# Softmax sums of a windowed attention, moved from matrix products with ones to a tree of additions on POOL with two transposes per batch

## The chip, the cores and the metric

The kernel runs on one core of a Trainium2 chip. The time of a run is the device time of that core in microseconds (us). Five engines work side by side, each through its own list of instructions in order, and wait for each other through semaphores: PE (TensorE, matrix products; its weight loads stand as PEld in the profile), DVE (VectorE), ACT (ScalarE), POOL (GpSimd) and SP (SyncE, which issues the DMAs here). Matrix products write to PSUM, which POOL does not touch in this kernel.

## The reference, cut to what matters

Thirty-two images of 56 x 56 positions with 32 channels go through two transformer blocks with windowed attention (7 x 7 windows, 4 heads of 8 channels, the second block with shifted windows and a mask), then through a linear attention and a mixture of experts. The part that the change touches is the softmax of the windowed attention:

```python
attn = jnp.einsum('bwhnd,bwhmd->bwhnm', q, k) * scale
if mask is not None:
    attn = attn + mask[None]
attn = jax.nn.softmax(attn, axis=-1)
out = jnp.einsum('bwhnm,bwhmd->bwhnd', attn, v)
```

A window has 49 queries and 49 keys per head. The kernel does not divide the exponentials before the product with v; it computes the unscaled product and the sum of the 49 exponentials of every query and head, and multiplies the product by the inverse of that sum afterwards.

## The kernel before, in words

An image lies in SBUF as four quarters of 14 rows, one on each group of 32 partitions, and is worked in two halves j = 0, 1. The windowed part of an image is a list of 93 steps, `window_steps` (L152), for the blocks t = 0, 1; the linear attention and the experts are a second list, `linear_steps` (L168). After the first image the two lists are merged: the window part of image i runs with the linear part of image i-1, and the tables `AFTER_PE`, `AFTER_ACT` and `AFTER_DVE` (L270 to L278) say for each engine how many linear steps follow each window step. POOL walks through the list by `AFTER_PE`, but its linear function is empty. The order on an engine is therefore fixed when the program is written; only the semaphores decide when it moves on.

The attention of a block t and a half j is a stretch of eleven steps `("scores", t, j, u)` and one `("tail", t, j)`. I call the four stretches of an image A (t=0, j=0), B (t=0, j=1), C (t=1, j=0) and D (t=1, j=1). A stretch has eight units u = 0 to 7. A unit holds two windows (49 queries each, at partitions 0 and 64 of 113) and for each query 8 x 49 scores (two window pairs, four heads). Its way through the engines:

- PE computes the scores of two units together (`scores_of_pair`, at u = 0, 2, 4, 6; products `wbank<-kbd,qs`).
- DVE takes the maximum (L1164) and subtracts it into one of four slots of `pr` (L1166).
- ACT takes the exponential in place one step later (L956, semaphore `p_ready`).
- PE transposes the 113 x 392 exponentials with four transposes another step later (L692), and ACT copies them to `pts` (L959, `pts_ready`).
- At steps 6 and 10 (`BATCH_STEPS`) PE works a batch of four units into one PSUM bank: 32 products of `pts` with the values `vbd`, and then 8 products of `pts` with `headone`, a matrix of zeros and ones, which put the sums of the exponentials into columns 256 to 451 of the same bank (`SUMS`, L707 to L711). Each product in 32-bit floats shows as two instructions in the trace, so 64 and 16.
- ACT turns the sums into their inverse by a logarithm and an exponential (`inverse_sums`, L918 to L923), and DVE multiplies (`normalise`, L1123, `ot`). `ot` goes to the projection (`proj`).

So an image has four stretches, 32 units and 8 batches. In the linear list a step `key` (28 of them) is two bf16 products and, at every odd number, a pair of products with `kf` that takes up two earlier keys; a step `query` is two bf16 products. ACT makes an exponential of each (`ex`) and DVE the features (`kf`, `qf`). POOL has little to do before the change: it spreads the keys of each half over the heads (`kbd`, L1038) and brings the loaded image into another order (`xt`, L1031).

## Time and profile before

| | us |
|---|---|
| median of three runs | 6669.53 (6665.19 to 6671.69) |
| the profiled execution, whole | 6661.23 |
| its span, first to last instruction | 6659.4 |
| PE busy | 6012.5 (90%) |
| DVE busy | 4612.6 (69%) |
| ACT busy | 3483.1 (52%) |
| POOL busy | 411.8 (6%) |
| mean granted TensorE clock | 0.975 of full |

The busy time of PE is modelled and pipelined; what a piece of work really takes on PE is read from one start to the next in the timeline. The first image has no linear work beside it (about the first 250 us of the span), and the linear part of the last image has no window work beside it; between these, 31 images run merged, one about every 201 to 205 us.

### The profile page before, as it was taken

The numbers are of one execution on the slowest core, as the hardware profiler recorded it, in microseconds if no ns is written. First come the engines' busy times: TensorE is split into PE (matmuls) and PEld (weight loads), VectorE is DVE, ScalarE is ACT, GpSimd is POOL, SyncE is SP. The second block draws the span as 40 slices with busy tenths as digits, with TensorE's granted clock in tenths as the row PEclk, the third lists the DMA queues.
The fourth block names the chain that finished last, engine by engine and source line by source line (L and its number), as shares of the span: only waits on it lengthen the run. The fifth ranks groups of instructions, "written<-read, shape, count | busy, mean of one in ns | idle before, by whom it ended". The sixth has DMA issues, their size and how long they took to land.

```text
span 6659.4 us, 137396 instructions
## 1 busy us (share of the span) xinstructions
PE 6012.5 (90%) x57524; PEld 3092.4 (46%) x57524; DVE 4612.6 (69%) x9656; ACT 3483.1 (52%) x6721; POOL 411.8 (6%) x164
## 2 busy tenths in 40 slices
PE   5899999998999999999999999999999899999996
PEld 3444444444444444444444444444444444444442
DVE  4577676677776776776776776767767767767775
ACT  2555555555555545555545555455555555555552
POOL 0000000000000000000000000000000000000000
PEclk8899999999999999999999999999999999999998
DMA  1000000000000000000000000000000000000000
GB/s 48 8 23 23 16 14 18 23 23 23 11 13 23 23 23 17 17 13 23 23 23 15 9 23 23 23 21 14 13 23 23 23 16 15 17 23 23 20 11 22
DMA packets 93112, 131.13 MB, mean 20 GB/s; under 512 B 22092, under 2 KB 75468, under 8 KB 91992
## 3 DMA queue, kind: packets, MB, share of 16 engines
q1 hardware_dynamic: 92504, 122.34, 7.4%
q8 instruction: 465, 7.62, 0.5%
q14 instruction: 143, 1.17, 0.1%
HBM read 19.48 MB, written 12.85 MB: 5 GB/s over the span
## 4 chain that ended last, share of the span: by engine, by line
PE 72%; DVE 19%; ACT 5%; issue 2%; DMA 0%; SPq 0%; DVEq 0%; ACTq 0%
PE lbank L597 36%; PE wbank L597 30%; PE wbank L692 6%; DVE pr L1166 2%; DVE mx L1164 2%; DVE qf L1245 2%; DVE vbd L1153 2%; DVE qf L1281 2%; ACT pts L959 1%; ACT xw L934 1%; DVE xl L1179 1%; DVE lrs L1198 1%; DVE lxparts L1202 1%; ACT lrs L984 1%; ACT lrs L986 1%
## 5 line engine op out<-in xcount | busy, mean ns | idle before, releaser
L1255 DVE TENSOR_TENSOR qf<-qf,lbank 128x392 f32<-128x392 f32 x1024 | 537.6, 559 | 403.6 <-PE lbank L597 394.3
L959 ACT ACTIVATE pts<-wbank 98x392 f32<-98x392 f32 x1024 | 508.7, 497 | 476.3 <-PE wbank L692 471.7
L989 ACT ACTIVATE ex<-lbank,cst 112x512 f32<-112x512 f32 x896 | 583.3, 685 | 327.5 <-PE lbank L597 327.4
L1038 POOL TENSOR_TENSOR kbd<-ks,cst 128x1568 f32<-128x1568 f32 x128 | 359.2, 2827 | 5991.0 <-DVE ks L1145 5991.0
L996 ACT ACTIVATE ex<-lbank,cst 128x392 f32<-128x392 f32 x1024 | 558.3, 586 | 322.0 <-PE lbank L597 322.0
L1164 DVE TENSOR_REDUCE mx<-wbank 113x8 f32<-113x392 f32 x1024 | 574.1, 561 | 213.2 <-PE wbank L597 207.3
L1231 DVE SCALAR_TENSOR_TENSOR kf<-ex,lbank 112x512 f32<-112x512 f32 x896 | 578.6, 684 | 197.1 <-ACT ex L989 195.4
L956 ACT ACTIVATE pr<-pr 113x392 f32<-113x392 f32 x1024 | 540.4, 528 | 307.4 <-DVE pr L1166 303.9
L597 PE MATMUL wbank<-xh,wts 128*128 128x392 f32 x1536 | 568.3, 510 | 101.2 <-DVE xh L1136 72.1
L692 PE MATMUL wbank<-cst,pr 113*98 113x113 f32 x4096 | 603.9, 270 | 45.4 <-ACT pts L959 44.6
L1245 DVE SCALAR_TENSOR_TENSOR qf<-ex,lbank 128x392 f32<-128x392 f32 x1024 | 528.1, 559 | 128.1 <-ACT ex L996 123.8
L1166 DVE TENSOR_TENSOR pr<-wbank,mx 113x392 f32<-113x392 f32 x1024 | 580.2, 567 | 35.3
L692 PEld LDWEIGHTS wbank<-cst,pr 113*98 113x98 f32 x4096 | 404.9, 129 | 384.2 <-ACT pts L959 199.9
L597 PE MATMUL wbank<-kbd,qs 32*49 32x196 f32 x8192 | 481.5, 338 | 47.8 <-DVE pr L1166 36.7
L597 PE MATMUL lbank<-lxparts,headsel 128*128 128x392 bf16 x2048 | 453.4, 333 | 55.7 <-DVE lxparts L1215 48.4
L970 ACT ACTIVATE hs<-wbank,bias 128x392 f32<-128x392 f32 x512 | 290.2, 588 | 370.6 <-PE wbank L597 350.2
L597 PE MATMUL lbank<-kf,xs 112*64 112x512 f32 x1792 | 483.3, 618 | 0.7 <-DVE kf L1231 0.7
L597 PEld LDWEIGHTS wbank<-xh,wts 128*128 128x128 f32 x1536 | 284.1, 193 | 329.8 <-DVE xh L1136 101.6
L940 ACT ACTIVATE rs<-wbank 128x392 f32<-128x392 f32 x256 | 123.5, 495 | 523.3 <-PE wbank L597 521.0
L597 PEld LDWEIGHTS wbank<-kbd,qs 32*49 32x49 f32 x8192 | 265.6, 120 | 280.0 <-DVE pr L1166 169.9
L597 PE MATMUL lbank<-qf,ms 128*64 128x392 f32 x2048 | 393.6, 505 | 1.6 <-DVE qf L1255 1.6
L597 PE MATMUL lbank<-xsa,wsa 128*128 128x392 bf16 x1024 | 341.1, 333 | 39.8 <-DVE qf L1245 38.9
(160 smaller groups left out, 9193.1 us busy)
## 6 DMA issues: line engine op xcount, KB each, us to landing
qf<-lxh SPq DMA_DIRECT2D x512, 98.0 KB, 2.2
xsa<-lxparts SPq DMA_DIRECT2D x512, 49.0 KB, 1.9
xin<-x_dram SPq DMA_DIRECT2D x32, 392.0 KB, 4.5
xsb<-lxparts SPq DMA_DIRECT2D x256, 49.0 KB, 1.9
out_dram<-yo SPq DMA_DIRECT2D x32, 392.0 KB, 3.2
qf<-weights_dram SPq DMA_DIRECT2D x1, 1600.0 KB, 6.3
qf<-consts_dram SPq DMA_DIRECT2D x1, 1536.0 KB, 10.6
cst<-consts_dram SPq DMA_DIRECT2D x1, 1434.0 KB, 7.4
```

The lines of the kernel that those rows point to most:

```text
L597: return nc.tensor.matmul(dst, lhsT, rhs, start=start, stop=stop)
L692: last = nc.tensor.transpose(bank[0:2 * WTOK, k * 128:k * 128 + PAIRQ], pr[:, (u - 2) % 4, k * 2 * WTOK:(k + 1) * 2 * WTOK], ident[0:PAIRQ ...
L956: nc.scalar.activation(pr[:, (u - 1) % 4, :], pr[:, (u - 1) % 4, :], ACT.Exp).then_inc(p_ready, 1)
L959: nc.scalar.activation(pts[:, (u - 2) % PTS_SLOTS, :, :, :].rearrange("p a b (m q) -> p (a b) m q", m=2), bank[0:2 * WTOK, :].rearrange("p ...
L989: nc.scalar.activation(ex[0:TILE, s[1] % 3, :], bank[0:TILE, :], ACT.Exp, bias=C("minus1", TILE)).then_inc(e_ready, 1)
L996: nc.scalar.activation(ex[:, u % 3, 0:HALF], bank[:, 0:HALF], ACT.Exp, bias=C("minus1")).then_inc(e_ready, 1)
L1038: nc.gpsimd.tensor_tensor(kbd[:, j, :, :, :], ks[:, j, :].rearrange("p (w q) -> p w q", q=WTOK).unsqueeze(2).broadcast_to(wide), C("headma ...
L1164: V.tensor_reduce(mx[:, u % 2, :], sc, AX_X, ALU.max).then_inc(mx_ready, 1)
L1166: V.tensor_tensor(pr[:, u % 4, :].rearrange("p (a k) -> p a k", k=WTOK), sc, mx[:, u % 2, :].unsqueeze(2).broadcast_to([PAIRQ, 2 * HEADS, ...
L1231: V.scalar_tensor_tensor(out=kf[:, k % 4, :], in0=ex[0:TILE, k % 3, :], scalar=1.0, in1=lbank[lplace[("zk", k)][0]][0:TILE, :], op0=ALU.mi ...
L1245: V.scalar_tensor_tensor(out=qf[:, u, :], in0=ex[:, u % 3, 0:HALF], scalar=1.0, in1=lbank[lplace[("zq", j, u)][0]][:, 0:HALF], op0=ALU.min ...
L1255: V.tensor_tensor(qf[:, u, :], qf[:, u, :], bank[:, 0:HALF], ALU.mult).then_inc(qn_ready, 1)
```

## The change

The products with `headone` go, with the constant itself and its setup. In their place POOL adds up the exponentials. At step `("scores", t, j, u)` for u = 1 to 8 it takes unit u-1 as soon as ACT has made its exponentials and its own previous unit is done (`zs_ready`): it adds keys 0 to 23 to keys 24 to 47, halves the 24 partial sums to 12, 6 and 3, adds the remaining three and key 48 with two small additions, and writes the sum of each query and head eight times side by side into `zb`, 32 columns for each of the four units of a batch. Each of these additions but one waits for the one before it through `zt_step`, since it reads what that one wrote. In the batch, PE waits for the fourth unit's `zs_ready` after its products with `vbd`, and transposes the 113 x 128 sums of the batch twice into the bank, where ACT reads them with a step of 64 columns instead of 49. DVE gets one more wait: before it overwrites a slot of `pr` it waits until POOL has summed the unit that lay there four units earlier. The three tables of the merged order are new throughout.

```diff
 BATCH_STEPS = (6, 10)
 PTS_SLOTS = 5
+PR_SLOTS = 4
 SUMS = 256
...
-AFTER_PE = (4, 1, 0, 1, 0, 2, 1, 0, 0, 3, 2, 2, 2, 1, 1, 2, 1, 0, 3, 1, 4, 2, 0, 3, 0, 2, 1, 3, 0, 0, 2, 2, 2, 4, 1,
+AFTER_PE = (7, 2, 0, 0, 0, 0, 0, 0, 0, 2, 2, 0, 3, 1, 1, 1, 1, 0, 1, 3, 1, 0, 4, 2, 2, 2, 1, 1, 0, 0, 2, 2, 3, 5, 0,
...
-        headone = sb("headone", [2 * WTOK, 2, CH])
...
+        zb = sb("zb", [PAIRQ, 2, 2, GROUPS * CH])
+        zt = sb("zt", [PAIRQ, 2 * HEADS, 24])
...
-                                           pts[:, (GROUPS * v + g) % PTS_SLOTS, pp, hp, m * WTOK:(m + 1) * WTOK], start=(hp, pp, m) == (0, 0, 0), stop=False)
-                        for hp in range(2):
-                            for g in range(GROUPS):
-                                last = mm(bank[32 * g:32 * g + 32, SUMS:SUMS + 4 * WTOK], headone[:, hp, :],
-                                          pts[:, (GROUPS * v + g) % PTS_SLOTS, :, hp, :], start=False, stop=hp == 1)
+                                           pts[:, (GROUPS * v + g) % PTS_SLOTS, pp, hp, m * WTOK:(m + 1) * WTOK], start=(hp, pp, m) == (0, 0, 0), stop=(hp, pp, m) == (1, 1, 1))
+                        pe.wait_ge(zs_ready, nth(n, 4 * UNITS, (2 * t + j) * UNITS + GROUPS * v + GROUPS - 1))
+                        for pp in range(2):
+                            last = nc.tensor.transpose(bank[:, SUMS + 128 * pp:SUMS + 128 * pp + PAIRQ], zb[:, v, pp, :], ident[0:PAIRQ, 0:PAIRQ])
                         last.then_inc(w_fill(("o", t, j, v)), 1)
...
-                nc.scalar.activation(rz[:, :], bank[:, SUMS:SUMS + 4 * WTOK], ACT.Ln).then_inc(lnz_ready, 1)
+                sums = bank[:, SUMS:SUMS + 256].rearrange("p (a m q) -> p a m q", a=2, m=2)[:, :, :, 0:WTOK]
+                nc.scalar.activation(rz[:, :].rearrange("p (a m q) -> p a m q", a=2, m=2), sums, ACT.Ln).then_inc(lnz_ready, 1)
...
+                elif s[0] == "scores" and 1 <= s[3] <= UNITS:
+
+                    _, t, j, u = s
+                    no = (2 * t + j) * UNITS + u - 1
+                    p = pr[:, (u - 1) % 4, :].rearrange("p (a k) -> p a k", k=WTOK)
+                    pool.wait_ge(p_ready, nth(n, 4 * UNITS, no))
+                    if no:
+                        pool.wait_ge(zs_ready, nth(n, 4 * UNITS, no - 1))
+                    elif n is not FIRST:
+                        pool.wait_ge(zs_ready, nth(n - 1, 4 * UNITS, 4 * UNITS - 1))
+                    nc.gpsimd.tensor_tensor(zt[:, :, 0:24], p[:, :, 0:24], p[:, :, 24:48], ALU.add).then_inc(zt_step, 1)
+                    width = 24
+                    for k, width in enumerate((12, 6, 3)):
+                        pool.wait_ge(zt_step, nth(n, 5 * 4 * UNITS, 5 * no + k))
+                        nc.gpsimd.tensor_tensor(zt[:, :, 0:width], zt[:, :, 0:width], zt[:, :, width:2 * width], ALU.add).then_inc(zt_step, 1)
+                    pool.wait_ge(zt_step, nth(n, 5 * 4 * UNITS, 5 * no + 3))
+                    nc.gpsimd.tensor_tensor(zt[:, :, 0], zt[:, :, 0], zt[:, :, 1], ALU.add)
+                    nc.gpsimd.tensor_tensor(zt[:, :, 2], zt[:, :, 2], p[:, :, WTOK - 1], ALU.add).then_inc(zt_step, 1)
+                    pool.wait_ge(zt_step, nth(n, 5 * 4 * UNITS, 5 * no + 4))
+                    v, g = (u - 1) // GROUPS, (u - 1) % GROUPS
+                    wide = [PAIRQ, 2, HEADS, DH]
+                    a, b = (zt[:, :, k].rearrange("p (a h) -> p a h", a=2).unsqueeze(3).broadcast_to(wide) for k in (0, 2))
+                    nc.gpsimd.tensor_tensor(zb[:, v, :, g * CH:(g + 1) * CH].rearrange("p a (h d) -> p a h d", d=DH), a, b, ALU.add).then_inc(zs_ready, 1)
...
+                        if no >= PR_SLOTS:
+                            dve.wait_ge(zs_ready, nth(n, 4 * UNITS, no - PR_SLOTS))
+                        elif n is not FIRST:
+                            dve.wait_ge(zs_ready, nth(n - 1, 4 * UNITS, no - PR_SLOTS + 4 * UNITS))
```

On POOL, the start of the program and the first image before the change: the reordering of the loaded image, the four spreadings of the keys, and then the next image.

```order
L1019 UNCONDITIONAL_BRANCH
L1031 ISA
L1031 TENSOR_TENSOR xt<-xin,cst 112x896
L1038 TENSOR_TENSOR kbd<-ks,cst 128x1568 x4
L1031 TENSOR_TENSOR xt<-xin,cst 112x896
```

And after the change, the same image up to the end of its first unit (`zt` holds the partial sums, `zb` the finished ones):

```order
L1033 TENSOR_TENSOR xt<-xin,cst 112x896
L1040 TENSOR_TENSOR kbd<-ks,cst 128x1568 x2
L1053 TENSOR_TENSOR zt<-pr 113x192
L1057 TENSOR_TENSOR zt<-zt 113x8x12
L1057 TENSOR_TENSOR zt<-zt 113x8x6
L1057 TENSOR_TENSOR zt<-zt 113x8x3
L1059 TENSOR_TENSOR zt<-zt 113x8
L1060 TENSOR_TENSOR zt<-zt,pr 113x8
L1065 TENSOR_TENSOR zb<-zt 113x2x32
```

The seven `zt` and `zb` rows come once for each of the 1024 units of a run.

On PE, before the change, the first batch of stretch B in the merged order, from the transposes of a unit (`cst,pr`) over the values and the ones to the next linear work (`xsa`, `xsb` with `wsa`, `wsb` are the query steps):

```order
L692 MATMUL wbank<-cst,pr 98x113 x4
L597 MATMUL wbank<-pts,vbd 32x49 x32
L597 MATMUL wbank<-pts,headone 32x196 x8
L692 MATMUL wbank<-cst,pr 98x113 x4
L597 MATMUL lbank<-xsa,wsa 128x392
L597 MATMUL lbank<-xsb,wsb 128x392
```

And after it, the same place (`kf,xs` is the last pair of the keys, `ubd,gs` the step `state`):

```order
L694 MATMUL wbank<-cst,pr 98x113 x4
L599 MATMUL wbank<-pts,vbd 32x49 x32
L712 MATMUL wbank<-cst,zb 128x113 x2
L694 MATMUL wbank<-cst,pr 98x113 x4
L599 MATMUL lbank<-kf,xs 64x512 x2
L694 MATMUL wbank<-cst,pr 98x113 x4
L599 MATMUL lbank<-ubd,gs 32x66 x16
L599 MATMUL lbank<-xsa,wsa 128x392
L599 MATMUL lbank<-xsb,wsb 128x392
```

The two transposes stand where the ones stood; the last keys and the state, which ran ahead of this batch, now follow it.

On ACT, before the change, the end of stretch A (its last copy `pts` and its sums `rz`) and the first exponential of B (`pr`), with the exponentials of the keys (`ex`) between:

```order
L959 ACTIVATE pts<-wbank 98x392
L989 ACTIVATE ex<-lbank,cst 112x512 x6
L921 ACTIVATE rz<-wbank 128x196
L923 ACTIVATE rz<-rz 128x196
L989 ACTIVATE ex<-lbank,cst 112x512
L956 ACTIVATE pr<-pr 113x392
```

And after it:

```order
L961 ACTIVATE pts<-wbank 98x392
L991 ACTIVATE ex<-lbank,cst 112x512 x2
L923 ACTIVATE rz<-wbank 128x196
L925 ACTIVATE rz<-rz 128x196
L991 ACTIVATE ex<-lbank,cst 112x512 x8
L958 ACTIVATE pr<-pr 113x392 x2
```

Eight exponentials of keys (16 to 23) now stand between the sums of A and the first exponential of B, where one stood before.

## Rows read from the trace of the kernel before

**Rows 1.** The page: span, engines, and the chain that ended last by engine

```profile
span 6659.4 us, 137396 instructions
PE 6012.5 (90%) x57524; PEld 3092.4 (46%) x57524; DVE 4612.6 (69%) x9656; ACT 3483.1 (52%) x6721; POOL 411.8 (6%) x164
PE 72%; DVE 19%; ACT 5%; issue 2%; DMA 0%; SPq 0%; DVEq 0%; ACTq 0%
```

**Rows 2.** Timeline of PE in stretch A of one image: start us, us, what

```profile
3280.05 0.88 PE L597 MATMUL wbank<-kbd,qs 32*49 32x196 f32 x16
3280.86 0.42 PE L597 MATMUL lbank<-wsa,xsa 128*112 128x512 bf16 x1
...
3282.92 0.38 PE L597 MATMUL lbank<-wsa,xsa 128*112 128x512 bf16 x1
...
3283.44 1.08 PE L597 MATMUL lbank<-kf,xs 112*64 112x512 f32 x4
3284.45 0.42 PE L597 MATMUL lbank<-wsa,xsa 128*112 128x512 bf16 x1
...
3295.50 0.92 PE L597 MATMUL wbank<-pts,vbd 98*32 98x49 f32 x64
3296.24 0.85 PE L597 MATMUL wbank<-pts,headone 98*32 98x196 f32 x16
3297.02 0.59 PE L692 MATMUL wbank<-cst,pr 113*98 113x113 f32 x4
3297.45 0.38 PE L597 MATMUL lbank<-wsa,xsa 128*112 128x512 bf16 x1
```

**Rows 3.** POOL's groups by line: busy us, mean ns, idle before

```profile
L1038 POOL TENSOR_TENSOR kbd<-ks,cst 128x1568 f32<-128x1568 f32 x128 | 359.2, 2827 | 5991.0 <-DVE ks L1145 5991.0
L1031 POOL TENSOR_TENSOR xt<-xin,cst 112x896 f32<-112x896 f32 x32 | 53.8, 1681 | 9.0 <-DMA wts<-weights_dram 9.0
```

**Rows 4.** Timeline, from the end of DVE's `ks` to the start of POOL's `kbd`

```profile
3271.48 0.62 DVE L1145 TENSOR_SCALAR ks<-wbank,bias 128x392 f32<-128x392 f32 x1
...
3272.18 2.83 POOL L1038 TENSOR_TENSOR kbd<-ks,cst 128x1568 f32<-128x1568 f32 x1 [99.44 <-DVE ks L1145]
```

**Rows 5.** Timeline of ACT in stretch A, first exponential and one key's

```profile
3284.27 0.53 ACT L956 ACTIVATE pr<-pr 113x392 f32<-113x392 f32 x1
3285.13 0.69 ACT L989 ACTIVATE ex<-lbank,cst 112x512 f32<-112x512 f32 x1 [0.33 <-PE lbank L597]
```

**Rows 6.** Timeline of PE in stretch B: the state and a query step

```profile
3319.03 0.67 PE L597 MATMUL lbank<-ubd,gs 128*32 128x66 f32 x32
3319.63 0.34 PE L597 MATMUL lbank<-xsa,wsa 128*128 128x392 bf16 x1
...
3319.98 0.33 PE L597 MATMUL lbank<-xsa,wsa 128*128 128x392 bf16 x1
```

**Rows 7.** Timeline of PE in stretch C: first scores, second batch's ones

```profile
3377.69 0.88 PE L597 MATMUL wbank<-kbd,qs 32*49 32x196 f32 x16
...
3404.55 0.85 PE L597 MATMUL wbank<-pts,headone 98*32 98x196 f32 x16
```

**Rows 8.** Timeline of stretch D: first scores, first exponential, second batch's ones

```profile
3408.34 0.88 PE L597 MATMUL wbank<-kbd,qs 32*49 32x196 f32 x16
...
3410.45 0.53 ACT L956 ACTIVATE pr<-pr 113x392 f32<-113x392 f32 x1 [4.26 <-DVE pr L1166]
...
3428.77 0.85 PE L597 MATMUL wbank<-pts,headone 98*32 98x196 f32 x16
```

**Rows 9.** A 5 us window after D: busy us of each engine, granted clock, DMA

```profile
3435.00:3440.00 5.00, 4.93 (x16) 2.52 (x15) 3.52 (x8) 1.00 (x2) 0.00 (x0) 0.56 0.17 40
```

**Rows 10.** Timeline of POOL, `xt` of three images in a row

```profile
3375.45 1.68 POOL L1031 TENSOR_TENSOR xt<-xin,cst 112x896 f32<-112x896 f32 x1
...
3579.16 1.68 POOL L1031 TENSOR_TENSOR xt<-xin,cst 112x896 f32<-112x896 f32 x1
...
3780.36 1.68 POOL L1031 TENSOR_TENSOR xt<-xin,cst 112x896 f32<-112x896 f32 x1
```

More of the change, by code:

```diff
@@ L266, in linear_fills @@
     return f
-AFTER_PE = (4, 1, 0, 1, 0, 2, 1, 0, 0, 3, 2, 2, 2, 1, 1, 2, 1, 0, 3, 1, 4, 2, 0, 3, 0, 2, 1, 3, 0, 0, 2, 2, 2, 4, 1,
-            2, 1, 0, 1, 1, 2, 0, 0, 2, 2, 4, 4, 3, 2, 1, 0, 0, 1, 3, 2, 2, 2, 3, 1, 4, 0, 2, 1, 2, 5, 2, 3, 2, 3, 1,
-            1, 2, 0, 2, 0, 0, 3, 1, 0, 2, 0, 0, 0, 1, 1, 3, 5, 3, 9, 3, 0, 0, 0)
-AFTER_ACT = (4, 0, 0, 0, 2, 0, 0, 0, 0, 0, 11, 0, 1, 1, 1, 1, 0, 2, 2, 2, 3, 3, 1, 0, 2, 2, 2, 1, 1, 0, 2, 1, 7, 0, 4,
-             0, 0, 0, 0, 1, 2, 0, 0, 1, 4, 1, 0, 0, 2, 0, 3, 0, 1, 13, 1, 0, 5, 1, 2, 2, 0, 6, 0, 0, 11, 0, 0, 0, 2,
-             0, 3, 1, 2, 0, 2, 0, 0, 0, 1, 2, 5, 0, 0, 8, 1, 1, 1, 3, 4, 5, 0, 0, 0)
-AFTER_DVE = (3, 0, 0, 5, 0, 0, 0, 1, 0, 3, 3, 0, 2, 0, 3, 1, 0, 2, 2, 4, 2, 2, 0, 0, 2, 2, 0, 0, 2, 3, 0, 1, 9, 0, 0,
-             1, 0, 0, 0, 3, 3, 0, 0, 3, 5, 2, 2, 2, 0, 4, 1, 1, 0, 3, 1, 3, 2, 1, 3, 0, 4, 2, 1, 4, 0, 4, 4, 2, 2, 2,
-             2, 1, 1, 0, 2, 1, 1, 0, 1, 0, 1, 1, 1, 2, 1, 1, 6, 1, 2, 11, 0, 0, 0)
+AFTER_PE = (7, 2, 0, 0, 0, 0, 0, 0, 0, 2, 2, 0, 3, 1, 1, 1, 1, 0, 1, 3, 1, 0, 4, 2, 2, 2, 1, 1, 0, 0, 2, 2, 3, 5, 0,
+            3, 3, 2, 0, 1, 0, 1, 0, 3, 2, 4, 4, 5, 1, 1, 1, 2, 0, 1, 1, 2, 0, 0, 6, 3, 0, 2, 2, 1, 3, 4, 4, 2, 2, 3,
+            0, 2, 0, 2, 1, 1, 1, 0, 0, 0, 2, 0, 11, 6, 1, 4, 1, 1, 1, 1, 0, 0, 0)
+AFTER_ACT = (4, 0, 0, 1, 0, 0, 4, 0, 3, 0, 1, 3, 0, 1, 1, 1, 1, 0, 1, 2, 1, 1, 8, 0, 0, 2, 0, 2, 2, 0, 1, 1, 6, 2, 0,
+             4, 2, 1, 0, 0, 2, 1, 0, 0, 6, 0, 0, 0, 5, 0, 0, 2, 11, 2, 3, 0, 1, 0, 3, 3, 0, 1, 3, 2, 0, 0, 1, 1, 1, 3,
+             0, 0, 13, 1, 2, 2, 0, 0, 0, 0, 4, 1, 0, 10, 0, 0, 5, 0, 0, 8, 0, 0, 0)
+AFTER_DVE = (0, 0, 0, 0, 8, 0, 0, 1, 0, 2, 2, 0, 2, 0, 2, 0, 1, 2, 4, 0, 0, 1, 4, 2, 2, 0, 2, 0, 2, 0, 3, 1, 8, 0, 0,
+             5, 3, 0, 0, 1, 1, 0, 2, 1, 3, 3, 2, 0, 5, 1, 3, 1, 1, 1, 2, 2, 0, 3, 2, 1, 3, 3, 1, 4, 2, 3, 0, 5, 2, 2,
+             1, 3, 0, 0, 2, 1, 0, 1, 1, 0, 3, 5, 4, 6, 1, 0, 6, 1, 1, 0, 0, 0, 0)
 def merged_steps(after=AFTER_PE):
@@ L396, in build @@
         mx_ready, d_ready, p_ready, pts_ready = sem("mx_ready"), sem("d_ready"), sem("p_ready"), sem("pts_ready")
-        lnz_ready, rz_ready, ot_ready, hs_ready = sem("lnz_ready"), sem("rz_ready"), sem("ot_ready"), sem("hs_ready")
+        zt_step, zs_ready, lnz_ready, rz_ready, ot_ready, hs_ready = sem("zt_step"), sem("zs_ready"), sem("lnz_ready"), sem("rz_ready"), sem("ot_ready"), sem("hs_ready")
         lsq_ready, lrstd_ready, lxh_ready, xs_ready = sem("lsq_ready"), sem("lrstd_ready"), sem("lxh_ready"), sem("xs_ready")
@@ L1076, in _ @@
             V.memset(vbd[:, :, :, :], 0.0)
-            step(V.memset(headone[:, :, :], 0.0))
-            for hp in range(2):
-                for i in range(2):
-                    V.tensor_copy(headone[:, hp, 16 * hp + DH * i:16 * hp + DH * i + DH],
-                                  C("vmask", 2 * WTOK)[:, i:i + 1].broadcast_to([2 * WTOK, DH]))
             V.memset(xsb[64:96, :, :], 1.0)
```

## The prediction

> **What bounds the kernel now.** I read the page first. PE is busy for 90% of the span, and the chain that ended last is PE for 72% of it and DVE for 19% [rows 1]: in most places the next matrix product starts when the last one lets it, and what is taken off PE there comes off the time. POOL is busy for 6% [rows 1]. Then I read the timeline of one merged image. In stretch A the PE rows follow each other without a gap: from the first scores of A at 3280.05 to the first products with ones at 3296.24 are 16.2 us [rows 2], and the pieces that I count below for the same steps make 15.95. So A is bound by PE alone. The reader should look for two more things: how long a batch's sums take on PE (3296.24 to 3297.02, [rows 2]), and what POOL's few instructions cost, since the change gives it 7 for each of 1024 units [rows 3].
>
> **What comes off PE.** The ones of a batch hold PE for 0.78 us, from one start to the next [rows 2]. In their place come two transposes. Four transposes of 98 columns take 0.43 us (3297.02 to 3297.45, [rows 2]), so two take 0.22, or 0.28 if 128 columns cost in proportion; I take 0.25. A batch saves 0.53 us. There are 8 batches in an image: if nothing else waits, 4.2 us per image, some 130 us over 31 merged images. This is the most that the change can give.
>
> **What POOL needs for a unit (P).** The trace has no POOL addition of this size. The two rows that it has lie on a line: (2827 - 1681) / (1568 - 896) = 1.705 ns per element and a fixed part of 1681 - 896 x 1.705 = 153 ns [rows 3]. The seven instructions work on 192, 96, 48, 24, 8, 8 and 64 elements per partition, 440 together: 0.75 us for the elements and 1.07 us for seven fixed parts, 1.82 us. Six of the seven wait for the one before: from the end of DVE's `ks` (3271.48 + 0.62) to POOL's start at 3272.18 are 80 ns [rows 4], so 0.48 us more. P is about 2.30 us. From below: with no fixed part, at kbd's 1.80 ns per element, P is 0.79 + 0.48 = 1.27. From above: with the fixed part doubled, 3.4. I take 2.30, by the line: it is nearest to `xt`, the smaller of the two rows.
>
> On this price the Trainium skill speaks (GPSIMD Engine Reference, section 3.1): an addition of two tensors costs POOL about 2.6 cycles per element, with 4497 ns for 2048 elements, which is more per element than the rows show, where one operand is a repeated one. An estimate from that page's figure would put P at about 2.5 us.
>
> **What waits for POOL.** POOL can begin a stretch when ACT has made the first exponential (E0), and from then the units follow each other P apart, since the units come faster than that: in D all eight are through DVE, ACT and PE when the second batch's ones start, 20.4 us after the first scores and 17.5 after E0 [rows 8]. PE waits at the first batch for unit 3 (E0 + 4P) and at the second for unit 7 (E0 + 8P). I count PE's own work up to these waits from the new order, from the start of the stretch's first scores. Prices [rows 2]: a pair of scores 0.81, a unit's transposes 0.43, a batch's values 0.83 with the gap ahead of them, a key 0.52 and a pair of kept keys 1.01. Four pairs, five transposes and the values make 6.22 us to the first wait of any stretch; three transposes, the values and the new transposes 2.38 more to the second.
>
> - **A.** E0 is 4.75 (3280.05 to 3284.27 + 0.53, [rows 2, 5]). The new order puts keys 4 to 10 ahead of the first wait: 7 x 0.52 + 3 x 1.01 = 6.67, with 6.22 and the 0.24 that my count lacked above 13.1. Unit 3 is ready at 4.75 + 9.2 = 13.95: a wait of 0.85. Then keys 11 to 15, 5.63, and 2.38: PE arrives at 21.95, unit 7 at 23.15: 1.2. Together 2.05 us.
> - **B.** ACT now makes the exponentials of keys 16 to 23 ahead of B's first one, and PE issues 20 to 23 after B's first scores: 0.81 + 4 x 0.52 + 1.01 = 3.9, then 0.69 and 0.53 [rows 5] and some handing over make E0 5.15. Own work to the first wait: 6.22 + 8 keys (8.2) = 14.4; unit 3 at 14.35: none. To the second: 2.38, one pair of keys 1.01, the state 0.60 and four queries of 0.35 [rows 6], 5.4, so 19.8; unit 7 at 23.55: **3.75 us**. The linear work that covers the first batch in the old order runs too early here to cover POOL.
> - **C.** The second batch came 26.9 us after the first scores [rows 7], with nearly the same linear steps between as now. POOL is done at E0 + 18.4, so it would need an E0 above 8: no wait.
> - **D.** E0 is 2.64 (3408.34 to 3410.45 + 0.53) and the ones of the second batch start at 20.4 [rows 8], end at 21.2. Unit 7 is ready at 21.05, and the transposes end at 21.3: the end of D stays where it was, and its 1.06 us are not gained.
>
> Per image: six batches in A, B and C give 3.2 us, the waits take 5.8, net 2.6 us slower; over 31 images 80 us. The first image has no linear work beside it, and POOL's chain about equals its old one: nothing. 6661 + 80 = 6741 for the profiled execution, which was 8 us under the median: **6750 us**.
>
> **What costs nothing.** DVE's new wait asks for a unit four earlier: unit 7's slot is free when unit 3 is summed, at 13.95 in A, about when its scores leave PE; what stands behind it on DVE (`kf`, then PE's keys) is at worst late by half a microsecond. If P were over 3 this cover would go, and DVE would stall in every stretch. `xt` now stands behind the sums of the previous image on POOL, but the image is wanted only after its expert work; the loads on SP keep their place. ACT reads as many sums as before. The linear steps that the tables move are the same in number and cost; I give them no gain.
>
> **Rivals.** All hang on P: A, B and D follow POOL, so one microsecond of P is 24 us per image, 740 us per run.
>
> 1. *POOL keeps up.* With P of 1.9, A and D have no wait and B 0.55 us: 3.7 us per image come off, 115 us: 6554; with all hidden 6540. For it: both bounds of P leave room below, and small instructions may start faster than the line says. Against it: 1.9 needs a fixed part under 100 ns. A P of about 2.2 makes no difference.
> 2. *POOL is slower still.* With P of 2.65, the waits grow by 24 x 0.35 = 8.4 us per image to a net 11 us: 7010. For it: the narrow rows of 3 and 1 elements are of a kind that the trace does not show. At P = 3.4 it is about 7570; that end I leave out as the one case in ten.
> 3. *The clock falls in B.* Shortly after D's second batch the trace shows the granted clock at 0.56 over a 5 us window, nearly all of it at 1.2 instead of 2.4 GHz [rows 9], and the image with that window took 203.7 us from `xt` to `xt`, the next one 201.2 [rows 10]. The new wait of 3.75 us in B lies in a stretch that ran at full clock. If it brings such a fall each time, 2.5 us per image, 78 us: 6830.
> 4. *DVE and POOL get in each other's way.* Additions with both inputs in SBUF stand in C and D on DVE. The Trainium skill (SBUF — State Buffer, on the port pair that DVE and POOL share) says that such a DVE instruction and a POOL instruction that reads SBUF block each other for the whole instruction. No row here shows it. About seven such instructions an image beside POOL's, each held up by half a POOL addition of 0.48 us (153 + 192 x 1.705), are 1.7 us per image, 50 us: 6800.
>
> By the page's P of 2.5, the sum would be 0.2 x 740 = 150 us higher, about 6900; it is the upper part of the forecast.
>
> **How the numbers follow.** Forecast, P from 2.2 to 2.5, rivals 3 and 4 included (0.08 and 0.04 of it): 0.40, from 6675 to 6900 by itself. No difference, P close to 2.2: 0.07. POOL keeps up, wholly or in part: 0.32. POOL slower than 2.5: 0.21. A change of 0.2%, 13 us, is about what a measurement of this kernel can tell from none. So faster 0.32, same 0.07, slower 0.61. The range goes from 6550 (nearly all hidden) to 7010 (rival 2).
>
> **What would show it.** Right: `zt` and `zb` instructions that sum to 1.8 us with gaps of about 80 ns, a new wait on PE for POOL's `zb`, over half of it at the second batch of B, none in C. Wrong: no such wait on PE's list and images of about 197 us (rival 1), or `zb` as a large releaser in A, B and D and waits of DVE's `pr` on POOL (rival 2). The forecast fails first if the line through two large instructions does not hold for small ones.

## The result and the profile after

The changed kernel takes **7159.73 us** (median of 4 runs, 7156.0 to 7163.92), the kernel before 6670.61 us beside it (6665.19 to 6682.0): a ratio of 1.0732, 95% interval 1.0716 to 1.0748. It is 489 us slower. The prediction was 6750 us with a range of 6550 to 7010: the direction is right, the time lies outside the range.

The page of the changed kernel: span, busy time of each engine, the granted clock of TensorE in 40 slices, and the share of each engine in the chain that ended last.

```profile
span 7156.8 us, 139403 instructions
PE 6167.7 (86%) x53940; PEld 3187.0 (45%) x53940; DVE 4659.1 (65%) x9651; ACT 3469.4 (48%) x6721; POOL 2667.9 (37%) x7332
...
PEclk7899999999999999998999989999999999899998
...
PE 55%; POOL 18%; DVE 15%; ACT 6%; issue 5%; DMA 0%; SPq 0%; POOLq 0%; DVEq 0%; ACTq 0%
```

Against [rows 1]: PE falls from 90% to 86% of a longer span, and POOL, which was not in the chain before, holds 18% of it. PE has fewer instructions and yet 155 us more busy time, since products at the lower clock last longer (mean granted clock 0.916, before 0.975).

What POOL pays is in its list of instructions: line, operation, tiles, shapes and count, then busy us and mean ns of one, then the idle time before them.

```profile
L1053 POOL TENSOR_TENSOR zt<-pr 113x192 f32<-113x192 f32 x1024 | 620.0, 605 | 1003.3 <-ACT pr L958 880.6 <-POOL zb L1065 5.2
L1057 POOL TENSOR_TENSOR zt<-zt 113x96 f32<-113x96 f32 x1024 | 400.7, 391 | 80.3
...
L1065 POOL TENSOR_TENSOR zb<-zt 113x64 f32<-113x64 f32 x1024 | 300.0, 293 | 80.4
L1057 POOL TENSOR_TENSOR zt<-zt 113x48 f32<-113x48 f32 x1024 | 297.2, 290 | 80.3
L1057 POOL TENSOR_TENSOR zt<-zt 113x24 f32<-113x24 f32 x1024 | 242.3, 237 | 80.1
L1060 POOL TENSOR_TENSOR zt<-zt,pr 113x8 f32<-113x8 f32 x1024 | 226.2, 221 | 0.0
L1059 POOL TENSOR_TENSOR zt<-zt 113x8 f32<-113x8 f32 x1024 | 222.1, 217 | 80.4
```

The seven means sum to 2.25 us; the idle column (80 us over 1024) is the 80 ns from one dependent instruction to the next that [rows 4] showed. In the timeline of POOL one whole unit, from its first addition to the next unit's:

```profile
3452.14 0.60 POOL L1053 TENSOR_TENSOR zt<-pr 113x192 f32<-113x192 f32 x1
3452.82 1.06 POOL L1057 TENSOR_TENSOR zt<-zt 113x96 f32<-113x96 f32 x3
...
3454.41 0.29 POOL L1065 TENSOR_TENSOR zb<-zt 113x64 f32<-113x64 f32 x1
3454.85 0.60 POOL L1053 TENSOR_TENSOR zt<-pr 113x192 f32<-113x192 f32 x1
```

3454.85 - 3452.14: P is 2.71 us (2.72 over several units), where the prediction took 2.30. From the last addition of a unit to the first of the next there are 0.15 us, not 0.08.

Who waits for it is in PE's list of waits (us in total, times, longest):

```profile
PE wbank L712 <- POOL zb L1065: 400.1, 147, 4.8
```

In the timeline of PE, from the end of one image to the middle of the next, the waits lie at the second batch of D (4.37 us), at both of A (1.69 and 1.41) and at both of B (1.48 and 4.58); C has none. The two long ones, what follows the one in D, and where the next projection stands behind the one in B:

```profile
3465.92 0.92 PE L599 MATMUL wbank<-pts,vbd 98*32 98x49 f32 x64 [0.68 <-ACT pts L961]
3471.21 0.64 PE L712 MATMUL wbank<-cst,zb 113*128 113x113 f32 x2 [4.37 <-POOL zb L1065]
3473.13 5.87 PE L599 MATMUL wbank<-ot,wts 128*128 128x196 f32 x24 [1.29 <-DVE ot L1143]
...
3582.56 0.64 PE L712 MATMUL wbank<-cst,zb 113*128 113x113 f32 x2 [4.58 <-POOL zb L1065]
...
3587.84 1.04 PE L599 MATMUL wbank<-ot,wts 128*128 128x392 f32 x2
```

The projection behind D's wait takes 5.87 us; the same 24 products took 4.51 us at 3430.93 in the kernel before. The windows of that place (busy us of PE, PEld, DVE, ACT and POOL, then granted clock, DMA share, GB/s) show why:

```profile
3465.00:3470.00 5.00, 1.16 (x67) 0.83 (x65) 2.60 (x7) 0.50 (x1) 4.09 (x13) 0.87 0.67 157
3470.00:3475.00 5.00, 2.50 (x9) 2.16 (x10) 2.11 (x7) 0.81 (x3) 2.55 (x6) 0.50 0.45 107
3475.00:3480.00 5.00, 4.72 (x25) 4.54 (x24) 4.20 (x11) 0.00 (x0) 0.00 (x0) 0.50 0.01 3
3480.00:3485.00 5.00, 4.26 (x17) 1.25 (x17) 3.28 (x8) 0.00 (x0) 0.00 (x0) 0.50 0.00 0
```

PE is busy for 1.16 of 5 us while it waits, and then the granted clock is 0.50 for 15 us: 1.2 in place of 2.4 GHz. In the kernel before the same place shows 0.75 for one window and 0.56 for the next [rows 9]. The shorter waits bring a fall too; here are the windows behind A's first wait and around the end of B's second:

```profile
3540.00:3545.00 5.00, 4.50 (x18) 2.39 (x19) 1.92 (x4) 2.23 (x6) 4.01 (x13) 0.66 0.02 3
...
3580.00:3585.00 5.00, 2.44 (x10) 1.05 (x14) 0.49 (x1) 1.04 (x2) 2.12 (x7) 0.64 0.00 0
3585.00:3590.00 5.00, 5.00 (x27) 1.81 (x20) 3.00 (x7) 3.02 (x7) 0.00 (x0) 0.68 0.00 0
```

Below, **half clock per image** is the sum over 5 us windows of 2 x (1 - granted clock) x 5 us, from 500 us on, over the images in that time: 6.6 us before, 33 us after. An image takes 218.3 us, from 202.4.

### The profile page after: what moved, and what is told of

Its sections match the earlier page's. It is cut to its first block, busy times and chain, and to the rows that moved or that the text cites. A ratio compares the mean times of both kernels' runs of the same rounds, so it can differ in the third digit from the quotient of the medians.

```text
span 7156.8 us, 139403 instructions
## 1 busy us (share of the span) xinstructions
PE 6167.7 (86%) x53940; PEld 3187.0 (45%) x53940; DVE 4659.1 (65%) x9651; ACT 3469.4 (48%) x6721; POOL 2667.9 (37%) x7332
## 4 chain that ended last, share of the span: by engine, by line
PE 55%; POOL 18%; DVE 15%; ACT 6%; issue 5%; DMA 0%; SPq 0%; POOLq 0%; DVEq 0%; ACTq 0%
PE lbank L599 32%; PE wbank L599 19%; POOL zt L1057 8%; POOL zt L1053 5%; PE wbank L694 3%; POOL zb L1065 2%; DVE vbd L1173 2%; POOL zt L1059 2%; POOL zt L1060 1%; DVE mx L1184 1%; PE wbank L712 1%; DVE pr L1190 1%; ACT pr L958 1%; ACT ex L991 1%; DVE qf L1305 1%
## 5 line engine op out<-in xcount | busy, mean ns | idle before, releaser
L1057 POOL TENSOR_TENSOR zt<-zt 113x96 f32<-113x96 f32 (+2 forms) x3072 | 940.3, 306 | 240.7
L1053 POOL TENSOR_TENSOR zt<-pr 113x192 f32<-113x192 f32 x1024 | 620.0, 605 | 1003.3 <-ACT pr L958 880.6
L1269 DVE SCALAR_TENSOR_TENSOR qf<-ex,lbank 128x392 f32<-128x392 f32 x1024 | 544.1, 559 | 327.6 <-ACT ex L998 312.9
L694 PE MATMUL wbank<-cst,pr 113*98 113x113 f32 x4096 | 624.7, 277 | 28.8 <-ACT pts L961 27.6
L1190 DVE TENSOR_TENSOR pr<-wbank,mx 113x392 f32<-113x392 f32 x1024 | 580.2, 567 | 79.4 <-POOL zb L1065 46.3
L694 PEld LDWEIGHTS wbank<-cst,pr 113*98 113x98 f32 x4096 | 428.7, 134 | 395.4 <-issue 184.8
L599 PE MATMUL lbank<-kf,xs 112*64 112x512 f32 x1792 | 508.4, 647 | 0.7 <-DVE kf L1255 0.7
L712 PE MATMUL wbank<-cst,zb 113*128 113x113 f32 x512 | 127.7, 340 | 400.3 <-POOL zb L1065 400.1
```

What stands on the lines that cost most here:

```text
L599: return nc.tensor.matmul(dst, lhsT, rhs, start=start, stop=stop)
L694: last = nc.tensor.transpose(bank[0:2 * WTOK, k * 128:k * 128 + PAIRQ], pr[:, (u - 2) % 4, k * 2 * WTOK:(k + 1) * 2 * WTOK], ident[0:PAIRQ ...
L1053: nc.gpsimd.tensor_tensor(zt[:, :, 0:24], p[:, :, 0:24], p[:, :, 24:48], ALU.add).then_inc(zt_step, 1)
L1057: nc.gpsimd.tensor_tensor(zt[:, :, 0:width], zt[:, :, 0:width], zt[:, :, width:2 * width], ALU.add).then_inc(zt_step, 1)
L1190: V.tensor_tensor(pr[:, u % 4, :].rearrange("p (a k) -> p a k", k=WTOK), sc, mx[:, u % 2, :].unsqueeze(2).broadcast_to([PAIRQ, 2 * HEADS, ...
L1269: V.scalar_tensor_tensor(out=qf[:, u, :], in0=ex[:, u % 3, 0:HALF], scalar=1.0, in1=lbank[lplace[("zq", j, u)][0]][:, 0:HALF], op0=ALU.min ...
```

## The experiments

**Theory P:** POOL's time per unit, larger than predicted, sets the waits, and these the time. **Rivals:** the new order costs by itself (O); the clock that falls behind D is a loss of its own (C); DVE instructions are held up beside POOL's (V). All times are medians; "order" means the three tables. Each ratio is to the kernel before on the same chip.

### The order, the tree, and POOL's price

**Order alone:** the kernel before with the three new tables.

```
-AFTER_PE = (4, 1, 0, 1, ...    +AFTER_PE = (7, 2, 0, 0, ...      (AFTER_ACT, AFTER_DVE alike)
```

> The kernel before (ones on PE), with the three tables of the change: the order alone. Theory P (POOL's 2.72 us per unit make PE wait, and the waits bring the slow clock): without POOL's sums no instruction waits longer, and the order alone moves little: 6620 to 6720 us, about 200 to 203 us per image, granted clock 0.96 to 0.98. Rival O (the new order itself costs, by putting linear work where it covers nothing): 6850 us or more, with waits on PE that the kernel before does not have.

Measured: 6686.77 us, ratio 1.0019 (1.001 to 1.0029): +14 us. Half clock per image is 17.4 us. The time is as theory P has it, though the clock (0.949) is below the 0.96 that it named.

**Tree in the old order:** the changed kernel with the old tables.

> The changed kernel with the three tables of before: the tree without the new order. Theory P: POOL's units still take 2.72 us and PE still waits for them in most stretches; the waits sit elsewhere but their sum is alike: 7050 to 7300 us. Rival O: with the old order back most of the loss goes: 6850 us or less.

Measured: 6977.48 us, ratio 1.0456 (1.044 to 1.0471). Neither text was right: it is 182 us less than with the new order, but still 305 us over before. PE's waits for `zb` sum to 248.7 us where the changed kernel has 400.1. The new order, which costs 14 us by itself, costs 182 under the tree, and 151 of these are longer waits for `zb`: the linear work that covered POOL lies elsewhere in it.

**One halving less** (P = 2.35; the sums leave out some keys):

```
-for k, width in enumerate((12, 6, 3)):
+for k, width in enumerate((12, 3)):
```

> The changed kernel without the halving of 113x48 (290 ns and one gap of 80 ns): the sums leave out some keys, and the logarithm gets a small bias so that it stays finite. P falls from 2.72 to 2.35 us, close to the 2.30 that the prediction took. Theory P with the prediction's own sensitivity (740 us of run per us of P): 7157 - 274 = 6885 us; with the share of the slow clock that the waits bring going too, down to 6780 us. If the prediction's model was right but for P, this run should land near its 6750 + 0.05 x 740 = 6790 us. Rival O: POOL isn't what counts, 7050 us or more. Rival S (the waits at the ends of D and B cost a fixed amount as soon as there is any wait): 6950 to 7050 us.

Measured: 6877.02 us, ratio 1.0302 (1.0287 to 1.0318). From 2.72 to 2.35 us the run falls by 283 us: 765 us per us of P, where the prediction worked out 740. But at 2.35 it is 87 us above the 6790 of the prediction's model: P is not all. PE's waits for `zb` sum to 206.3 us here, 193.8 less than in the changed kernel, so the waits alone are not the whole 283 either; the account of the prediction below comes back to both.

**First and last addition only** (P = 1.13; the sums leave out most keys). Below it is called the short tree:

> The changed kernel with only the first addition and the last one of each unit on POOL (113x192 and 113x64; the sums leave out most keys, the logarithm has a small bias): P is 605 + 80 + 293 + 150 ns = 1.13 us. Theory P: no wait for the sums anywhere, images of about 197 us, the granted clock back at 0.97, and the time below before by up to the 4.2 us per image that come off PE: 6530 to 6600 us. Rival O: the order, the transposes and the longer hold of the bank cost by themselves: 6800 us or more.

Measured: 6626.13 us, ratio 0.9928 (0.9911 to 0.9945). PE has no wait for `zb` on its list, as theory P has it, but the time is 26 us over its band and the clock 0.941 where it named 0.97. So this is the change with its waits gone: 61 us under the order alone, 47 under before, where up to 130 were predicted. Half clock per image: 20.8 us.

The steps between DVE's eight `ot` of an image, medians over 20 images, show where each kernel's time lies (A1 is A's first batch):

| us from ... to | A1-A2 | A2-B1 | B1-B2 | B2-C1 | C1-C2 | C2-D1 | D1-D2 | D2-A1 |
|---|---|---|---|---|---|---|---|---|
| before | 11.36 | 15.36 | 8.98 | 63.57 | 8.55 | 18.80 | 4.86 | 70.41 |
| order alone | 7.40 | 20.10 | 9.28 | 65.64 | 8.29 | 18.80 | 4.87 | 67.90 |
| P = 1.13 | 7.05 | 19.52 | 8.91 | 65.82 | 7.86 | 18.43 | 5.36 | 68.38 |
| P = 2.35 | 8.66 | 19.64 | 13.60 | 65.95 | 7.86 | 18.44 | 6.79 | 67.75 |
| P = 2.72 (after) | 9.51 | 21.08 | 15.69 | 66.25 | 7.86 | 18.34 | 9.18 | 70.35 |

The last row less the third is 16.9 us per image: 6.8 up to B's second batch, 3.8 up to D's second, 2.5 and 1.6 up to A's second and B's first, 2.0 up to A's first (which itself waits 1.7 for POOL), none in C.

### The clock behind D

**The short tree in the old order:**

> The short tree of the run before (first and last addition only, sums incomplete, small bias in the logarithm) with the tables of before: two transposes in place of the ones, POOL at 1.13 us per unit, old order. Theory C (that run kept only 47 of the 130 us because the new order loses clock behind stretch D: 17 to 20 us of half clock per image where before shows 6.5): with the old order the half clock goes back to about 7 us per image and the time to 6540 to 6580 us. Rival F (taking the ones off PE makes PE idle longer at D's end and brings the fall by itself, whatever the order): half clock of 15 us or more per image, 6600 us or more. Rival W (the 0.53 us per batch are not on the path in most batches): half clock as before, but 6610 to 6640 us.

Measured: 6714.85 us, ratio 1.0061 (1.0046 to 1.0076), half clock per image 15.8 us. Both figures are what rival F names; but the kernel is also slower than before, though PE never waits for POOL and has less to do, which no text names. Between D's last `ot` and the next A's first the old order goes from 70.41 to 73.34 us, and half clock per image from 6.6 to 15.8. More on it below.

**Filling:** 11 products that nobody reads, where PE idles at D's end (the short tree, new order):

```
+for _ in range(2): mm(bank[:, 0:128], ident, ident)   # ahead of D's last transposes; 2 ahead of the second values
+bank = w_claim(pe, n, ("proj", t, j))                 # claimed ahead of the wait for ot now, in every projection
+for _ in range(7): mm(bank[:, 0:128], ident, ident)   # in that bank, behind D only
 pe.wait_ge(ot_ready, ...)
```

> The short tree in the new order (6626 us, 20.5 us of half clock per image), and 11 products of ident with ident that nobody reads, put where PE idles at the end of stretch D: 2 ahead of the last unit's transposes, 2 ahead of the second batch's values, 7 ahead of the projection, into banks that the next instructions overwrite. Theory C (the fall of the clock behind D is on the path and comes from PE's idling there): the fall gets shorter by at least half and 3 to 8 us per image come off: 6380 to 6540 us, although PE has more to do. Rival H (the slow stretch hides behind DVE's and ACT's work anyway): fall shorter, time 6600 to 6640 us. Rival N (so little filling doesn't hold the clock): half clock as before, 6625 to 6680 us.

Measured: 6576.4 us, ratio 0.9856 (0.9841 to 0.987): 50 us less for more work on PE, half clock per image from 20.8 to 9.3 us. In PE's timeline first the projection of the short tree without filling, then in the filled kernel the projection and what comes next:

```profile
3006.49 5.88 PE L599 MATMUL wbank<-ot,wts 128*128 128x196 f32 x24 [1.69 <-DVE ot L1136]
```

```profile
2984.87 3.18 PE L601 MATMUL wbank<-ot,wts 128*128 128x196 f32 x24
2990.27 0.86 PE L601 MATMUL lbank<-identb,gparts 112*96 112x112 bf16 x7 [2.22 <-DVE gparts L1365]
```

The projection is 2.7 us shorter, the image only 1.6: PE now waits 2.22 us for the gates that DVE makes. That is why less came off than the 3 to 8 us per image that were expected.

**Filling the kernel before:**

> The kernel before with the same 11 products that nobody reads at the end of stretch D. Theory C: its 6.5 us of half clock per image go to 3 or less, and the time by 1 to 3 us per image: 6580 to 6640 us. Rival H or N: 6660 to 6700 us.

Measured: 6656.87 us, ratio 0.9978 (0.9968 to 0.9987): 14 us less, half clock per image 1.3 us. The time lies between the two bands, 17 us over theory C's and 3 under the rivals'.

**Filling the changed kernel** (2, 20 and 12 products; POOL as it is):

> The changed kernel with products that nobody reads at the end of stretch D: 2 ahead of the last unit's transposes, 20 ahead of the second batch's values (about as long as the 4.4 us that PE waits there for POOL), 12 ahead of the projection. POOL and its waits stay. In the short tree 11 such products took 10 us of half clock and 1.6 us of time per image away. Theory C (part of the loss of the change is the clock that the wait in D brings): half clock from 30.5 to 14 to 20 us per image, 1.5 to 3 us of time per image: 7065 to 7115 us. Rival P0 (it is the waiting alone that costs, the clock behind it costs nothing): 7145 to 7200 us.

Measured: 7120.77 us, ratio 1.0671 (1.0655 to 1.0687): 39 us less, half clock per image (counted over all images) from 33 to 21 us. The time lies between the two bands, 6 us over theory C's. The clock behind D is a loss of its own, of 1.3 us per image, a little under the 1.5 expected.

**The order alone, filled:**

> The ones on PE in the new order (6687 us, 17 us of half clock per image) with the 11 unread products. Theory C (the order costs only by its clock): 6645 to 6660 us, no worse than the kernel before with the same filling (6657). Rival O (the order costs work as well): 6670 us or more.

Measured: 6658.75 us, ratio 0.9986 (0.9976 to 0.9995), against 6656.87 for the old order filled. The 14 us of the new order are the clock's; without the tree it costs no work. Half clock per image is still about 9 us here, against 1.3 in the old order at the same time, so not all of it is paid for in time.

### POOL beside DVE

In the short tree one of DVE's gate instructions, which takes 392 ns in the kernel before, has a mean of 1272 ns. Its row in DVE's timeline, and POOL's at the same time:

```profile
3003.64 1.33 DVE L1332 TENSOR_TENSOR gl<-gl,gm 112x224 f32<-112x224 f32 x1
```

```profile
3002.87 1.86 POOL L1033 TENSOR_TENSOR xt<-xin,cst 112x896 f32<-112x896 f32 x1
```

`xt` ends at 3004.73 and `gl` at 3004.97: `gl` does not end until `xt` is through. The Trainium skill (SBUF — State Buffer, section "Who interferes with whom") says that a DVE instruction with two SBUF inputs and a GpSimd instruction that reads SBUF contend for ports that they share. The trace agrees, 1272 against 392 ns. The change brought them together: behind the sums of D on POOL, `xt` falls beside the gates. In the changed kernel the same instruction takes 663 ns. So I issued it earlier, behind the last `kbd`:

```
 nc.gpsimd.tensor_tensor(kbd[:, j, :, :, :], ...)
+if (t, j) == (1, 1) and n < IMAGES - 1: load_image(n + 1)    # what the "load" step did
```

> The short tree in the new order (6626 us), with POOL's xt of the next image issued right behind the last kbd, ahead of stretch C's sums, in place of behind D's sums. Theory V (POOL's xt of 1.84 us holds up DVE's gl at the end of D: 1272 ns where it takes 392, and the projection waits for DVE there): gl back at 0.39 us, 0.9 us per image come off, 28 us, and perhaps a little of the half clock: 6585 to 6605 us. Rival H (the gate instructions are not on the path): 6620 to 6630 us.

Measured: 6617.82 us (6606.1 to 6624.65), ratio 0.9922 (0.9907 to 0.9936), where the short tree has 0.9911 to 0.9945: no clear difference, and not the 28 us of theory V. `gl` is back at 393 ns.

> The same with the 11 unread products at D's end. Theory V plus C (port and clock are two separate losses): 6576 - 28 = 6548 us, 6535 to 6560, which is the 6540 that the prediction gave for sums wholly hidden. Rival X (one loss seen twice: the port only matters through the idle time that brings the clock down): 6570 to 6580 us.

Measured: 6576.41 us, ratio 0.9863 (0.9848 to 0.9878): the same as with `xt` late. That is rival X's band, but DVE's timeline shows another reason for it than the clock:

```profile
2982.74 0.19 DVE L1352 TENSOR_TENSOR gm<-gm 112x28 f32<-112x28 f32 x1
2984.01 0.36 DVE L1153 TENSOR_TENSOR ot<-wbank,rz 128x196 f32<-128x196 f32 x1 [1.08 <-ACT rz L936]
```

DVE, free earlier, waits 1.08 us for ACT's inverse ahead of `ot`, and the gates behind it are as late as before: with `xt` late, `ot` follows without a wait. A stall of 0.88 us in each image cost nothing.

**The short tree, old order, `xt` early and filled:**

> The short tree (sums incomplete) in the order of before, with xt issued ahead of C's sums and the 11 unread products at D's end. Theory C plus V: what the short tree lost in the old order (6715 us) was the clock and the xt behind D; both gone, the 1.4 us per image that it saved between the batches are left: 6657 - 43 = 6615 us, 6595 to 6630. Rival (DVE's split of the denominators, held up by POOL in C, takes as much as the batches save): 6645 us or more.

Measured: 6631.47 us (6623.25 to 6644.68), ratio 0.9944 (0.9925 to 0.9963), 1 us over the band of theory C plus V: 83 us under the short tree in that order, 25 under the filled kernel before; half clock per image 3.6 us. So what the short tree lost in the old order lay behind D; the run does not part `xt` from the clock there.

### A cheaper tree, and the best version

**Two units per instruction:** eight additions for a pair in place of fourteen, on twice the elements, whole sums.

```
-p = pr[:, (u - 1) % 4, :].rearrange("p (a k) -> p a k", k=WTOK)
+p = pr[:, i:i + 2, :].rearrange("p s (a k) -> p (s a) k", k=WTOK)     # at every second step
```

> The whole sums, with POOL's tree over two units at a time (seven instructions on twice the elements, the last one in two halves: eight per pair in place of fourteen), in the order of before. By the rows of the changed kernel (605, 391, 290, 220 ns and 2.2 ns per further element) a pair costs 1.03 + 0.61 + 0.39 + 0.29 + 0.24 + 0.24 + 2 x 0.29 + 0.55 of gaps = 3.93 us, 1.97 per unit. Theory P: at 1.97 the waits in A, B and C go, and what is left is D, where the last pair is ready 3.93 us after its second exponential, some 1.8 us of wait: 6580 to 6680 us. If fixed costs per instruction were not what makes P large (the price per element being 4 ns or more), a pair costs 5 us and the run 6850 us or more.

Measured: 6776.01 us, ratio 1.0156 (1.0141 to 1.0171), 61 us over the short tree in that order. POOL's list has the two largest additions of a pair at

```profile
L1055 POOL TENSOR_TENSOR zt<-pr 113x384 f32<-113x384 f32 x512 | 522.0, 1019 | 1572.3 <-ACT pr L958 1554.0
L1058 POOL TENSOR_TENSOR zt<-zt 113x192 f32<-113x192 f32 x512 | 310.6, 607 | 40.2
```

(1019 - 607) / 192 = 2.15 ns per element. PE waits for `zb` once per image, 63.8 us in all and up to 2.2 us in D: the pair's price and the place of the wait were right. The run was 96 us over the text's upper end, since that order takes 6715 us already without a wait for POOL.

**Pairs in the new order:**

> The changed kernel, whole sums, with POOL's tree over two units at a time, in the new order, no filling. In the old order the pairs cost 61 us more than the short tree, all of it PE's wait for the last pair in D (63.8 us in the list of waits). Theory P: the same in the new order, and at the second batch of B unit 7 (17.9 us after the first exponential: 2.5 + 4 x 3.85) comes 0.7 us after PE: 6626 + 61 + 20 = 6710 us, 6680 to 6740. Rival O (the new order makes the tree wait in more places whatever its price): 6800 us or more.

Measured: 6731.38 us, ratio 1.0089 (1.0074 to 1.0105), inside theory P's band: 428 us under the changed kernel with the same sums and the same order. PE's waits for `zb` are 69.0 us; half clock per image 23.5 us.

**Pairs in A, B and C, the ones on PE in D, filled.** In this run and the next three `zb` has room for one batch instead of two, and POOL waits until PE has read the one before; these waits are 2.3 us of the run at most.

```
-pe.wait_ge(zs_ready, ...)              # and two transposes
+if (t, j) != (1, 1): ...               # as now;  else: the headone products of the kernel before
```

> Whole sums: POOL's tree over pairs of units in stretches A, B and C, the ones on PE in D (where the short tree won nothing between the two batches), the 11 unread products at D's end, new order. Theory: no wait for POOL in D, about 0.7 us in B, a clock that falls little: 6626 + 20 - 50 = 6590 us, 6560 to 6620, faster than both kernels. If the ones in D do cost their 0.78 us, up to 6640 us.

Measured: 6627.1 us, ratio 0.9935 (0.992 to 0.9949). Faster than both kernels, 7 us over the first band of the text and inside its second. The waits for `zb` are down to 10.2 us, but PE's wait for `lxparts` has grown:

```profile
PE lbank L602 <- DVE lxparts L1273: 99.2, 64, 3.8
```

In the order alone it is 59.0 us. In C DVE splits the denominators beside POOL's additions. DVE's instruction and POOL's, from the timelines:

```profile
3171.37 1.07 DVE L1269 CAST lxparts<-lrs 128x392 bf16<-128x392 f32 x1
```

```profile
3170.77 1.45 POOL L1078 TENSOR_TENSOR zt<-pr 113x384 f32<-113x384 f32 x1 [0.65 <-ACT pr L981]
```

Both are stretched: the CAST takes 0.36 us a quarter of an image earlier, at 3122.59, where POOL is idle, and the addition 1.02 at 3179.55.

**The same in the old order:**

> The same in the order of before. The short tree saved 0.45, 0.1, 0.38 and 0.42 us between the batches of A, B and C there, and lost 2.9 us behind D. Theory: with ones and filling in D nothing is lost behind D: 6657 - 1.4 x 31 = 6615 us, 6590 to 6640. If what the short tree lost behind D came from elsewhere than D's end, 6680 us or more.

Measured: 6659.62 us, ratio 0.9982 (0.9973 to 0.9992), 20 us over the text's band and no better than the filled kernel before (6656.87). A, B and C win 0.63, 0.35 and 0.42 us between their batches, and from B2 to C1 1.35 are lost (63.55 to 64.90), where the wait for `lxparts` rises from 48.3 to 76.1 us.

**Single units in C:**

> Whole sums: pairs of units on POOL in A and B, single units in C, the ones on PE in D, 11 unread products, new order. In the version with pairs in C too (6627 us) DVE's split of the denominators in C was held up by POOL's additions of 1.0 us (a CAST of 365 ns took 1080, and PE's wait for lxparts rose from 59 to 99 us of the run). Theory V: with single units the additions beside it are 0.6 us, the wait falls to 75 to 85 us, and the time to 6600 to 6615 us. Rival H: 6620 to 6635 us; if single units at 2.72 us come late in C, 6640 us or more.

Measured: 6629.47 us, ratio 0.9939 (0.9925 to 0.9954). The wait for `lxparts` falls to 81.9 us as theory V expects, but the time stays: rival H's band.

**The ones on PE in C too:**

> Whole sums: pairs of units on POOL in A and B only, the ones on PE in C and D, the 11 unread products, new order. Theory V (POOL's additions beside DVE's split in C gave back what C's two batches saved): PE's wait for lxparts goes back from 99 to about 59 us of the run; the saving in A and B, 1.0 us per image, stays: 6659 - 33 = 6626 us, 6615 to 6635, no slower than with C on POOL. Rival H (the split isn't on the path): C's 0.43 us are missed and the run is 6640 us or more.

Measured: 6624.23 us, ratio 0.9931 (0.9916 to 0.9946), inside theory V's band, and the lowest median with whole sums, though 3 us under the pairs in C is no clear difference. The wait for `lxparts` is that of the order alone:

```profile
PE lbank L602 <- DVE lxparts L1273: 58.8, 64, 3.8
```

So what C's two batches win on PE, the split beside POOL loses.

## Why the prediction was wrong

**The step that failed is the price P.** The line through two large rows [rows 3] gave 1.705 ns per element and 153 ns fixed, 1.82 us for seven instructions; they took 2.25. Between 192 and 96 elements the changed kernel shows (605 - 391) / 96 = 2.23 ns per element, and an addition of 8 elements takes 217 to 221 ns, where the line gives 167. Half of what is missing is in the slope (440 elements at 0.5 ns, 0.22 us), half in the fixed parts. The two rows are multiplications, in `xt` with one operand that repeats and in `kbd` with two; the first six instructions of the tree are additions of two operands that do not. Which of these differences makes the line cheaper no run shows. The rule that the prediction set beside it (the Trainium skill, GPSIMD Engine Reference, section 3.1: 4497 ns for 2048 elements, by estimate 2.2 ns each) agrees with the measured 2.15 to 2.23 ns, and the prediction took the line instead. The gaps were right at 80 ns, but for 150 ns between units. (For D the prediction also reads 17.5 us from the first exponential to the ones; its rows give 17.8, and no term uses it.)

**What that was worth.** P is 0.42 us over the 2.30 taken; by the measured slope of 765 us per us that is 321 of the 410 us by which the forecast missed. The sensitivity itself (740) was right within 4%, but partly by luck: it counts nothing but waits, and PE's waits for `zb` grow by 193.8 of the 283 us between P = 2.35 and 2.72. The rest is mostly products at half clock behind the waits, below.

Most of the map was right: waits in A and B, the longest at B's second batch, none in C, and no cover for POOL in B in the new order. But B's second batch has a third of the waits in the changed kernel, not over half. At P = 2.35 (medians over 20 images), A and B wait for 4.9 us where the prediction's numbers give 6.6, and D's second batch for 2.0 where they give 21.4 - 20.4 = 1.0. It was rival 2, POOL slower still, that came true, with the signs named for it; its price of 2.65 was 7010 us, and at 2.72 the prediction's formula gives 7061.

**The other 89 us.** By the measured points, P = 2.30 would have been 6877 - 0.05 x 765 = 6839 us. Without its waits the forecast is 6750 - 31 x 5.8 = 6570 us, and the short tree, which has no wait for `zb`, takes 6626: 56 us of the 89. Two causes are measured for these. The clock behind D: filling gives the short tree 50 us and the kernel before 14, so 36 us more are lost there than before. And DVE beside POOL: PE's wait for `lxparts` grows from 58.9 us with the order alone to 77.9 with the short tree, both filled, 19 us. The remaining 33 us lie around the waits, where the clock in B costs 48 us at P = 2.35 (next paragraph) and the shorter waits in A and B give some of it back; they were not split further.

**The rivals.** Rival 3 (the clock) came true as well. It expected the fall at B's wait, at 2.5 us per image. From the transposes behind that wait to the next projection PE runs the same products without a gap in both kernels, and takes 5.28 us (3582.56 to 3587.84) where the short tree, at a clock of 1.00, takes 2.85:

```profile
3105.22 0.41 PE L712 MATMUL wbank<-cst,zb 113*128 113x113 f32 x2
...
3108.07 0.88 PE L599 MATMUL wbank<-ot,wts 128*128 128x392 f32 x2
```

That is 2.4 us per image, and 1.55 at P = 2.35 (4.40 us). What the prediction did not see is that the wait in A brings a fall too (PE's own work between A's two waits goes from 7.8 us in the short tree to 9.5, at P = 2.35 it is 7.9), and that the longest fall lies behind D, where it saw the end of the stretch unchanged. The changed kernel takes 534 us more than the short tree: 400 are PE's waits for `zb`, and by these readings 75 and 52 the clock in B and A. Only the fall behind D was taken away by a run (39 us of the changed kernel); A's and B's are read from the timelines. Rival 4 (DVE beside POOL) is real, and where it lies on the path (PE's wait for `lxparts`) it is 0.6 us per image with the short tree and 1.3 with pairs in C; the largest hold-up of all, `gl`, cost nothing. Rival 1 fell with P.

**The waits of DVE** that were costed at nothing ("if P were over 3") came partly at 2.72: DVE's `pr` waits 46.3 us of the run for `zb`, in 62 places, once in A (0.2 us) and once in B (1.2 us) of an image. No run shows whether they lengthen it.

## What to carry to other kernels

Price an instruction on an engine that will be new to the critical path from rows with the same operation, operands and size, not only the same engine, and hold the two ends of its price against the slope: here 0.42 us per unit were 321 us of the run. A wait of PE can cost twice, once as time and once as the clock of what follows, so price both, and look for what PE can do in it. Work that moves to POOL must also be checked against what DVE does in the same microseconds, and whether that instruction has slack behind it.

## What the hardware showed that was not expected

- Products that nobody reads made four kernels faster: 11 of 128x128x128 per image took 50 us off the short tree, 28 off the order alone and 14 off the kernel before, and 34 took 39 us off the changed kernel.
- Behind a wait of 1.69 us in A the granted clock was 0.66 over 5 us, and behind one of 4.58 us in B 0.64 and 0.68: the same products took 5.28 us there in place of 2.85.
- In the old order the short tree has less work on PE, no wait for POOL, and yet takes 44 us more than the ones.
- DVE's `gl` of 392 ns took 1272 ns beside POOL's `xt`, a CAST of 0.36 us took 1.07 beside an addition of 384 elements, and POOL's addition grew from 1.02 to 1.45 us at the same time.
- POOL's smallest additions, 8 elements, still take 217 to 221 ns.
